# Index lists of the row gathers fetched from DRAM by the sync engine, in the edge stage of a graph network kernel

**Profiler page.** The page is one execution under the profiler, slowest core; times in us unless marked ns, Lnnn a source line. Parts: engine busy times, 40 slices in busy tenths (PEclk is TensorE's granted clock), DMA queues, the critical chain, the costliest instruction groups (busy, mean ns, idle before and its releaser), DMA issues. The chain is left out here.

```text
span 4065.6 us, 83116 instructions
## 1 busy us (share of the span) xinstructions
PE 3582.9 (88%) x19261; PEld 2537.9 (62%) x19261; DVE 2680.0 (66%) x7896; ACT 2165.9 (53%) x6792; POOL 2358.2 (58%) x3851
## 2 busy tenths in 40 slices
PE   5999999999979999999999986898888888888860
PEld 4777777777755555555555544666666666666650
DVE  6666666666644555555555547888878877877766
ACT  3333333333323333333333325888888888888863
POOL 6888888888842222222222226777777777777752
PEclk9999999999989999999999987999999999999985
DMA  6555555555530000000000002333333333333363
GB/s 196 151 152 152 151 149 153 149 151 151 151 80 17 21 21 21 21 21 21 23 21 23 21 16 80 93 92 90 91 91 89 91 89 90 88 88 88 88 83 116
DMA packets 204763, 353.87 MB, mean 87 GB/s; under 512 B 47874, under 2 KB 143620, under 8 KB 204740
## 3 DMA queue, kind: packets, MB, share of 16 engines
q0 software_dynamic: 88800, 247.64, 22.4%
q1 hardware_dynamic: 115940, 105.98, 8.8%
HBM read 333.91 MB, written 19.52 MB: 87 GB/s over the span
## 5 line engine op out<-in xcount | busy, mean ns | idle before, releaser
L1080 POOL DMA_INDIRECT sums<-wh_table,gidx x984 | 989.6, 1006 | 396.4 <-issue 388.3
L1146 ACT ACTIVATE sums<-sums 128x64 f32<-128x64 f32 x3864 | 970.9, 334 | 0.0
L452 POOL DMA_INDIRECT arena<-in_x,idx x866 | 840.8, 971 | 204.2 <-issue 196.9
L777 PE MATMUL ps<-w2s,arena 128*128 128x512 f32 x1568 | 689.1, 592 | 3.0 <-ACT arena L849 3.0
L1298 DVE TENSOR_REDUCE arena<-ps_top 128x4 f32<-128x512 f32 x972 | 622.4, 685 | 63.1 <-PE ps_top L1215 63.0
L487 ACT ACTIVATE arena<-ps_hid 128x512 f32<-128x512 f32 x433 | 259.1, 598 | 734.3 <-PE ps_hid L514 611.5
L529 PE MATMUL ps_sum<-arena 128*128 128x256 f32 x1728 | 565.3, 409 | 36.2 <-DMA arena<-in_x,idx 19.0
L1227 PE MATMUL ps_att<-sums 128*128 128x260 f32 x1926 | 595.0, 420 | 0.0
L531 PE MATMUL ps_sum<-arena 128*128 128x258 f32 x1728 | 517.9, 382 | 0.0
L585 DVE TENSOR_TENSOR sums<-sums,ps_sum 128x512 f32 x432 | 297.0, 688 | 333.2 <-PE ps_sum L531 332.1
L777 PEld LDWEIGHTS ps<-w2s,arena 128*128 128x128 f32 x1568 | 294.1, 190 | 334.3 <-issue 328.1
(11 more groups left out here) (160 smaller groups left out, 5332.8 us busy)
## 6 DMA issues: line engine op xcount, KB each, us to landing
arena<-in_eaT SPq DMA_DIRECT2D x868, 64.0 KB
sums<-wh_table,gidx POOLq DMA_INDIRECT x984, 2.8
arena<-in_x,idx POOLq DMA_INDIRECT x866
arena<-in_x SPq DMA_DIRECT2D x98, 128.0 KB, 2.2
wh_table<-arena SPq DMA_DIRECT2D x49, 133.0 KB, 2.0
x_rows<-arena SPq DMA_DIRECT2D x49, 128.0 KB, 1.7
sums<-x_rows SPq DMA_DIRECT2D x7, 896.0 KB, 7.1
out_rows<-sums SPq DMA_DIRECT2D x7, 896.0 KB
```

Of the source, the lines that this page charges most:

```text
L452: g.indirect_dma_start(xg[:, UNIT * (p % AHEAD) + k, :], None, x, bass.IndirectOffsetOnAxis(ap=idx[p % AHEAD][:, k:k + 1], axis=0)).then_i ...
L777: mm = t_.matmul(to, rowsT[:, k, :], weights[:, k, :], start=(k == 0), stop=(k == n - 1))
L1080: g.indirect_dma_start(rows_by_slot[:, GROUP * u + k, :], None, e["table"], bass.IndirectOffsetOnAxis(ap=idx[u][:, k:k + 1], axis=0)).then ...
L1146: ins = a.activation(row[:, 0:C], row[:, 0:C], ACT.Copy, scale=row[:, C:GROW])
```

**Timings so far.**

- times of three runs: 4072.22, 4077.28, 4081.05 us
- span of the profiled execution (first to last instruction): 4065.6 us
- time of the profiled execution itself: not among the records; the three times above stand for it
- busy, share of the span: PE 88%, PEld 62%, DVE 66%, ACT 53%, POOL 58%
- mean granted TensorE clock: 0.958
- DMA, mean over the span: 353.87 MB, 87 GB/s

**Computes.**

```
e   = relu(edge_attr @ ee_w1 + ee_b1) @ ee_w2 + ee_b2      # edge_attr: 100000 x 64
msg = x[src] + e                                           # x: 6250 x 256, rows gathered by src
agg = segment_sum(msg, dst, num_segments=n)
h   = (1.0 + eps) * x + agg                                # then an MLP with layer norms
```

**Change tried.** SyncE now issues one more DMA for each unit, which writes the unit's list of source numbers straight from DRAM (128 x 2 int32). GpSimd waits for it to land instead of copying. SyncE waits for the unit's matmuls of four units ago (`sum_mm`) before this DMA, and so before the two loads of edge attributes behind it, which waited only for `low_set` before. Each side also counts up a semaphore that nothing waits for (`slot_free`, `listed`).

```diff
-            idx_set = many("idx_set")
+            idx_in, listed, slot_free = many("idx_in"), phase_sem("listed"), phase_sem("slot_free")
...
                 def load(p):
 
                     tile, _ = walk.place()
+                    rounds.seen(sum_mm, p - AHEAD)
                     rounds.seen(low_set, p - AHEAD)
+                    sp.sem_inc(slot_free, 1)
+                    sp.dma_start(idx[p % AHEAD][:, :], srcT[:, bass.ds(tile, UNIT)]).then_inc(idx_in[p % AHEAD], 16)
                     for q in range(2):
                         sp.dma_start(ea[q * EDIM:(q + 1) * EDIM, p % AHEAD, :],
                                      eaT[:, bass.ds(tile * P, UNIT * P)]).then_inc(ea_in[q][p % AHEAD], 16)
...
-                for s in idx_set:
-                    pool.sem_inc(s, 1)
-                rounds, walk = Rounds(pool, plan, "xg"), Walk(pool, plan, "xg")
-
-                def index(p):
-                    tile, _ = walk.place()
+                rounds = Rounds(pool, plan, "xg")
+
+                def gather(p):
+
                     rounds.seen(sum_mm, p - AHEAD)
-                    g.tensor_copy(idx[p % AHEAD][:, :], src_cols[:, bass.ds(tile, UNIT)]).then_inc(
-                        idx_set[p % AHEAD], 1)
-
-                def gather(p):
-
-                    rounds.seen(idx_set, p)
-                    walk.advance()
+                    rounds.landed(idx_in, p)
+                    pool.sem_inc(listed, 1)
                     for k in range(UNIT):
                         g.indirect_dma_start(xg[:, UNIT * (p % AHEAD) + k, :], None, x,
...
-                index(0)
-                walk.advance()
-                index(1)
                 gather(0)
                 with pool.Fori(0, rounds.trips):
                     rounds.begin()
                     for u in range(AHEAD):
-                        index(u + 2)
                         gather(u + 1)
                     rounds.end()
 
-                for k in range(UNIT):
-                    pool.wait_ge(xg_in[k], pool.snap(rounds.trips * 16) + 16)
+                for s in idx_in[0:2] + xg_in[0:UNIT]:
+                    pool.wait_ge(s, pool.snap(rounds.trips * 16) + 16)
```

**After the run.** Change in run time: +0.7%.

| | before | after |
|---|---|---|
| median of four runs | 4077.03 us | 4106.77 us |
| lowest and highest | 4072.22, 4081.05 us | 4101.52, 4110.03 us |
| profiled execution: its time, span | | 4104.72 us, 4102.7 us |
| last load of edge attributes issued | 1159.5 us | 1193.5 us |
| last unit added to the sums, start | 1173.6 us | 1199.8 us |

The ratio is 1.007, 95% interval 1.0056 to 1.0084: slower, by 30 us. The last two rows, from the traces, place most of the loss in the edge stage: its last addition comes 26 us later. (The loads differ by more, since they are now also asked for later.) The forecast was 4052 us.

What follows compares the result with a forecast made beforehand. The prediction took GpSimd to bound the edge stage: 2 x (0.97 + 0.30) = 2.54 us a unit, 0.06 us less, over 433 units 28 us, of which 25 us was kept. It forecast 4052 us, range 4028 to 4125.

Steps and rivals of the forecast that it cites:

- GpSimd sets the pace, 2.61 us a unit, and TensorE has room below: Edge stage: GpSimd's gathers and copies bound each unit of two edge tiles at 2.61 us; TensorE's floor estimated at 2.3 us.
- The copy and its short gap become one gap, 0.06 us less a unit, 28 us in all: GpSimd: 0.20 us copy and 0.15 us gap become one 0.30 us gap; 2.54 us a unit, 28 us over 433 units.
- The list should be there: GpSimd's wait: the list lands perhaps 3 us after the slot-freeing matmul; GpSimd runs about 5 us behind that matmul.
- The attributes have two periods, 5 us; I estimate 4.9 us. That is close: SyncE's attribute loads: 0.1 + 1.6 us for issues, 2.2 to land, about 1 to split, before the hidden matmuls.
- the 0.1 us from those matmuls to SyncE's first issue: SyncE's queue: first term of the 4.9 us attribute estimate, given as 0.1 + 1.6 us for three issues.
- The way to a slower kernel that was named: Attribute loop: landing under load takes 1 us longer, so the period becomes 2.85 us and the time about 4180 us.
- its 2.3 us for TensorE: Edge stage: TensorE's own floor for a unit, estimated from its 0.32 us a unit of waiting for gathered rows.
- The likeliest case: Whole kernel: faster by over 0.2%, chance 0.57; predicted time 4052 us.
- The slower kernel: Whole kernel: slower by over 0.2%, chance 0.28.

**Why the prediction was wrong.**

The kernel became 30 us slower (4077.0 to 4106.8 us) where 25 us faster was forecast. The main cause: the loads of edge attributes now wait for the matmuls of four units ago and stand behind the issue of the list of source numbers on SyncE, so they land too late for ScalarE and VectorE, which split them into two parts, and for the matmuls of the hidden layer. TensorE's weight loads waited 166.8 us for the split attributes between 100 and 1140 us, and hardly at all before. With SyncE's side of the change alone, GpSimd copying as before, the kernel took 4112.1 us against 4069.1; with the whole change but the attribute loads moved ahead of the wait it took 4050.3 us.

- **"GpSimd sets the pace, 2.61 us a unit, and TensorE has room below": right for the kernel before.** With four fixed lists and no copies the kernel took 4023.1 us against 4069.8, and its unit 2.51 us.
- **"The copy and its short gap become one gap, 0.06 us less a unit, 28 us in all": right in kind, too small.** The run with fixed lists won 47 us, about 0.10 us a unit. The gap was as forecast, 97.2 us for 319 gathers, 0.30 us each. What was left out is that the gathers themselves became shorter, 951 ns against 971 ns before, 0.04 us a unit.
- **"The list should be there": partly wrong.** In the run with the attribute loads ahead of the wait, GpSimd's idle time was 268.2 us for 814 gathers; 0.30 us each makes 244, so 24 us were spent on late lists, besides what the added packets cost (a list load alone, without the wait, cost 7 us). Together they are about the 28 us by which that run (-18.8 us) fell short of the one with fixed lists (-46.7 us), though the two ran on two chips.
- **"The attributes have two periods, 5 us; I estimate 4.9 us. That is close": the step that failed.** From the end of the matmuls that free a slot to the hidden matmuls that use the slot again, 5.52 us passed on average (336 turns of the trace between 200 and 1100 us). The term that was mis-sized is the 0.1 us from those matmuls to SyncE's first issue: it was 0.58 us on average, and 1.15 us in a long turn of 5.91 us. The others were right: 1.68 us for the three issues (estimate 1.6), 2.24 us to land (2.2), 1.02 us for the two splitting operations (1). With 5.5 us in place of 4.9 the same sum gives 2.76 us a unit and a slower kernel; the measured unit was 2.66 us.
- **The way to a slower kernel that was named was this loop**, with 1 us more of landing, 2.85 us a unit and 4180 us. That sum is wrong in itself: 4.9 + 1 us over two units is 2.95 us, some 4220 us. And the loop does not go round in two units. Its matmuls come in the order hidden, sums, hidden, sums; the attributes of unit p wait for the sums of unit p-4 and feed the hidden layer ahead of the sums of unit p-1. So the delay and one unit's own matmuls (2.48 us on average in the trace) share three units: (5.52 + 2.48) / 3 = 2.67 us, which is the measured unit, as it has to be where this loop binds. By this count the forecast's 5.9 us and its 2.3 us for TensorE make 2.73 us and some 4130 us, and its 4.9 us make 2.40 us, which would not have bound. With the 0.53 us from the list's issue to the first load's out of the loop, the estimate is 2.49 us, under GpSimd's 2.61, and the run with the wait alone lost nothing.
- **The likeliest case was set on the 0.1 us between an estimated 4.9 us and an available 5.** The slower kernel had its chance, but that was the smaller one, and no run or row stood behind the 0.1 us for SyncE. That the whole change lost 30 us and SyncE's side alone 43 may be GpSimd, freed of the copy, giving some back; the two were not measured side by side, and no run separates it.

On the landing, the Trainium skill says in "DMA: Bandwidth & Descriptors", section "Anatomy of one DMA — SWDGE (gpsimd) path", that a transfer issued from GpSimd has a fixed cost of about 2.0 us, most of it the wait for the write to be confirmed. These loads are issued by SyncE, but the 1.89 us in the long turn, and 2.24 us on average, for 64 KB are of that size. The same page of the Trainium skill, section "Issuing engines are not separate DMA queues", calls the time in which a sequencer issues a DMA usually small relative to the DMA itself. Here it was not small: the issues of a unit took 0.34 + 1.15 = 1.49 us in that turn, beside 1.89 us of landing, and the measurement decides.

Two rivals were tried. That the added packets or the issue of the list cost the time: with a list load alone, ahead of the attribute loads but without the wait, the kernel took 4076.8 us against 4069.8, so they explain 7 us, not 43. The DMA engines' busy share rose from 0.51 to 0.55 with the change, but it was 0.56 in the faster run with the attribute loads ahead of the wait. That the wait by itself costs it: with the wait alone the kernel took 4070.5 us against 4069.1, no difference. Only both together cost 43 us. With the wait alone, ScalarE already stood waiting for attributes for 651.9 us without any loss, so the slack was used up but not overdrawn; the list's place ahead of the loads overdraws it. Part of this was misjudged a second time: with the list behind the attribute loads, after the same wait, I expected 4055 to 4075 us and measured 4089.9, as then the list was late and GpSimd idled some 59 us for it.

Left open: what the 0.58 us between the matmuls and SyncE's issue are made of, and why they vary from turn to turn (the matmuls' ends are modelled in the trace), and how much of the remaining cost of the best variant is late lists and how much packets.

**What to carry to other kernels.**

A new wait on an in-order queue delays everything behind it: before moving work to an idle engine, write down for each transfer behind the wait when it is asked for now and then, and put what has the shorter slack first. Follow the loop through the order of every engine in it, and count how many units it spans. When such a loop is estimated within a few per cent of the time it has, take the estimate as a coin toss and the wait as likely to bind. An engine's long wait is no sign of a loss by itself: 651.9 us of waiting for attributes cost nothing, and 524.9 us of it went with a slower kernel; look at the wait of the engine that the stage's pace hangs on.

**What the runs showed of the hardware.**

- With nothing between them, a gather of 128 rows started 0.30 us after the end of the one before, and gathers took 951 ns on average (fixed lists). In the kernel before, with a 196 ns copy ahead of every second gather, they took 971 ns. Taking the copy away saved about 0.10 us a unit of two gathers.
- From the modelled end of a matmul to the issue of a DMA on SyncE that waits for it, 0.58 us passed on average over 336 turns, 1.15 us in one and 0.26 us in another shown above, against the 0.1 us that was estimated.
- The list load of 1 KB, 128 x 8 bytes, occupied SyncE's queue for 0.34 us in the kernel after, against 0.53 us for a 64 KB load of 64 rows.
